# Key rows of an attention unit loaded straight from SBUF in place of a scratch in DRAM

## The chip, the cores and the metric

One core of one Trainium2 chip. The metric is the device time of one execution in microseconds (us), from its first to its last instruction and what lies around it; lower is better.

## The reference, cut to what matters

A small Perceiver: 2 batches of 128 tokens of width 128, two layers. Each layer has cross attention over 2048 context tokens (16 heads of 8 dimensions), self attention and a feed-forward step (the second is a mixture of experts). The change touches the cross attention alone:

```python
q = einsum('bfd,dnh->bfnh', layernorm(x), wq) * 8 ** -0.5
k = einsum('btd,dnh->btnh', ctx, wk)          # t = 2048, n = 16 heads, h = 8
v = einsum('btd,dnh->btnh', ctx, wv)
weights = softmax(einsum('btnh,bfnh->bnft', k, q) + bias)
x = x + einsum('bfnh,nhd->bfd', einsum('bnft,btnh->bfnh', weights, v), wo)
```

## The kernel before, in words

**Units.** Cross attention runs once a layer (`cross(l)`, l = 0, 1) over NN = 16 units. Unit n stands for heads 2p and 2p+1 of one batch (p = n % 8, batch n // 8). For a unit TensorE makes the scores twice: first with queries on the partitions (`a_head`, 4 steps w = 0 to 3, from which VectorE takes the row maxima at L672), then with keys on the partitions (`b_unit`, 8 steps, from which ScalarE makes the exponentials at L461), and then sums with the values (`pv_group`). `heads` (L1013) turns the sum of a unit with `sel_o`, a part of the weight block wB. While unit n is in its b steps (k = 0 to 3), the a steps of units n+1 and n+2 run between them: step w = 0 of unit n+2 stands in k = 2 of unit n (L1033).

**Keys.** The product is computed in bf16 parts that together have float32's accuracy. The keys of both batches lie in `kparts` (128 partitions = 16 heads x 8 dimensions; 3 parts; 4096 columns). ScalarE writes part 0 (L415), VectorE part 1 (L643), GpSimd part 2 (L313, semaphore `k_low`). A matmul of a unit wants each head's 8 rows of each part repeated (`K_TIMES` = 3, 2, 1 times) on 48 neighbouring partitions of `kpair[u]`, head a at partition 64a. `kpair` has U = 4 buffers; unit n uses buffer n % 4, and its load waits until unit n-4 has done its b steps (`b_done`, L254).

**How the rows get there.** SyncE's queue (SP) first stores the parts in `k_scratch` in DRAM, by halves of a batch (`store_k`, L238, three DMAs of 256 KB each, after the wait for `k_low`). Once both halves have landed (`k_stored`), `load_head` (L213) issues three DMAs for a head, of 96, 64 and 32 KB, so six for a unit, from `k_scratch` into `kpair`. The first head of unit 0 is issued by SP (L261), the second by ScalarE's queue (L547); all others by SP in the order of L262 to L290. The weight block wB is asked for behind unit 2 (L264). TensorE waits for it (`in_B`) ahead of the first b step (L1029). TensorE waits for the load of unit n ahead of its a step w = 0 (`k_loaded`, L967).

**What else is in SP's queue.** Between the units of layer 0: stores of batch 1's keys (L268), `biases` and `wC` (L270, L272); behind layer 0's units the block wM and the index-dependent weights (L275 to L281), and then layer 1's stores and loads. Layer 1's keys of batch 0 are made while layer 0's units 14 and 15 run (L463, L1019); before they overwrite `kparts`, ScalarE waits for `k_stored0` (L414) and GpSimd for `k_stored1` (L323).

Of the kernel before, what the change touches and what calls it, by code (L numbers as in the profile page):

```python
# [8 lines left out]
BF16 = mybir.dt.bfloat16  # L9
# [8 lines left out]
B = 2  # L18
H = 16
HD = P // H  # L20
SK = 2048
NP = H // 2
NN = NP * B
KB = SK // P
PARTS = 3

SLOTS = [(0, 0), (0, 1), (0, 2), (1, 0), (1, 1), (2, 0)]
K_TIMES = [sum(kp == part for kp, _ in SLOTS) for part in range(PARTS)]
K_LOADS = 2 * PARTS
K_BASE = [sum(K_TIMES[:part]) * HD for part in range(PARTS)]  # L30
HR = len(SLOTS) * HD
HOFF = 64
# [5 lines left out]
U = 4  # L38
# [31 lines left out]
def perceiver_kernel(nc, packA, packB, packC, packR, packM, ffnW, ffnb, mask, ctxT, selq_d, rep_d, out):  # L70
    with ExitStack() as ctx:
        def sb(name, shape, dt=F32):
            return ctx.enter_context(nc.sbuf_tensor(name, shape, dt))
# [3 lines left out]
        def S(name):  # L77
            if name not in sems:
                sems[name] = ctx.enter_context(nc.semaphore(name))
            return sems[name]  # L80

        bank = ctx.enter_context(nc.psum_tensor("bank", [P, 8, 512], F32))
        kscr = nc.dram_tensor("k_scratch", (2, B, PARTS, H, HD, SK), BF16, kind="Internal").ap()

        wA = sb("wA", [P, PK_A_W])
        wB = sb("wB", [P, PK_B_W])
        wC = sb("wC", [64, PK_C_W])
# [9 lines left out]
        kparts = sb("kparts", [P, PARTS, B * SK], BF16)  # L97
# [4 lines left out]
        kpair = [sb(f"kpair{i}", [P, SK], BF16) for i in range(U)]  # L102
# [104 lines left out]
        def k_bank(l, c):  # L207
            return K1_BANK[c] if l else 4 + c
# [1 line left out]
        def v_bank(l, c):  # L210
            return 7 - c % 2 if l else 2 + c % 2

        def load_head(eng, l, p, b, u, a):  # L213

            for kp in range(PARTS):
                times = K_TIMES[kp]
                row = a * HOFF + K_BASE[kp]
                src = kscr[l, b, kp, p * 2 + a:p * 2 + a + 1, :, :].rearrange("h d t -> (h d) t")
                src = src.unsqueeze(1).to_broadcast([HD, times, SK])
                eng.dma_start(kpair[u][row:row + times * HD, :], src).then_inc(S(f"k_loaded{u}"), 16)  # L220

        block = ctx.enter_context(nc.Block())


        @block.sync
        def _(sp):
            sp.dma_start(wA[:, 0:PK_A1_W], packA[:, 0:PK_A1_W]).then_inc(S("in_A"), 16)
            sp.dma_start(ctxT_s[:, 0:1024], ctxT[:, 0:1024]).then_inc(S("in_ctx0"), 16)
            sp.dma_start(wA[:, PK_A1_W:PK_A_W], packA[:, PK_A1_W:PK_A_W]).then_inc(S("in_A2"), 16)
            sp.dma_start(ctxT_s[:, 1024:2048], ctxT[:, 1024:2048]).then_inc(S("in_ctx1"), 16)  # L230
            sp.dma_start(selq[:, :].bitcast(U16), selq_d).then_inc(S("in_selq"), 16)
            for c in range(2, 4):
                sp.dma_start(ctxT_s[:, c * 1024:(c + 1) * 1024], ctxT[:, c * 1024:(c + 1) * 1024]) \
                    .then_inc(S(f"in_ctx{c}"), 16)
            for b in range(B):
                sp.dma_start(mask_s[:, b, :], mask[b, 0, :, :]).then_inc(S(f"in_mask{b}"), 16)

            def store_k(l, b, half):  # L238

                sp.wait_ge(S("k_low"), 8 * l + 4 * b + 2 * half + 2)  # L240
                t = half * SK // 2
                for kp in range(PARTS):
                    sp.dma_start(kscr[l, b, kp, :, :, t:t + SK // 2],
                                 kparts[:, kp, b * SK + t:b * SK + t + SK // 2]).then_inc(S(f"k_stored{b}"), 16)

            def load_k(l, p, b, u):
                for a in range(2):
                    load_head(sp, l, p, b, u, a)

            def cross_k(l, n):  # L250
                if n % NP == 0:
                    sp.wait_ge(S(f"k_stored{n // NP}"), 16 * 2 * PARTS * (l + 1))
                if l or n >= U:
                    sp.wait_ge(S("b_done"), 8 * (NN * l + n - U + 1))  # L254
                load_k(l, n % NP, n // NP, n % U)

            for half in range(2):
                store_k(0, 0, half)
            sp.wait_ge(S("k_stored0"), 16 * 2 * PARTS)
            sp.wait_ge(S("k_ones"), U)  # L260
            load_head(sp, 0, 0, 0, 0, 0)  # L261
            for n in range(1, 3):  # L262
                cross_k(0, n)
            sp.dma_start(wB[:, :], packB).then_inc(S("in_B"), 16)  # L264
            for n in range(3, 6):
                cross_k(0, n)
            for half in range(2):
                store_k(0, 1, half)  # L268
                cross_k(0, 6 + half)
            sp.dma_start(biases[:, :, :].rearrange("p k d -> p (k d)"),  # L270
                         packR[0:1, PK_R["bo1"]:PK_R["bo1"] + 3 * P].to_broadcast([P, 3 * P])).then_inc(S("in_bias"), 16)
            sp.dma_start(wC[:, :], packC).then_inc(S("in_C"), 16)  # L272
            for n in range(8, NN):
                cross_k(0, n)
            sp.dma_start(wM[:, :], packM).then_inc(S("in_M"), 16)  # L275
            sp.dma_start(rep[:, :].bitcast(U16), rep_d).then_inc(S("in_M"), 16)

            sp.wait_ge(S("idx"), 1)
            idx = sp.value_load(gidx[0:1, 0:1], min_val=0, max_val=7)
            sp.dma_start(wsel[:, :], ffnW[bass.ds(idx, 1), :, :]).then_inc(S("in_sel"), 16)  # L280
            sp.dma_start(bsel[:, :], ffnb[bass.ds(idx, 1), :].to_broadcast([P, P])).then_inc(S("in_sel"), 16)  # L281
            for half in range(2):
                store_k(1, 0, half)
            for n in range(6):
                cross_k(1, n)
            for half in range(2):
                store_k(1, 1, half)
                cross_k(1, 6 + half)
            for n in range(8, NN):
                cross_k(1, n)  # L290
            sp.wait_ge(S("y_ready"), 2)
            sp.dma_start(out.rearrange("b t d -> t b d"), x).then_inc(S("out_done"), 16)
            sp.wait_ge(S("out_done"), 16)
# [3 lines left out]
        def _(pool):  # L297
# [18 lines left out]
            def split_k(l, i):  # L316

                cols = slice((4 + i) * 512, (5 + i) * 512)
                done = 3 * (4 * l + i)
                pool.wait_ge(S("k_staged"), 4 * l + i + 1)  # L320
                pool.wait_ge(S("k_low"), 8 * l + 4 + i)
                if l and i == 0:
                    pool.wait_ge(S("k_stored1"), 16 * 2 * PARTS)  # L323
                pool.tensor_copy(kparts[:, 0, cols], s_sb[:, i, :]).then_inc(S("k_pool"), 1)
                pool.wait_ge(S("k_pool"), done + 1)
                pool.tensor_tensor(k_rest[i][:, :], s_sb[:, i, :], kparts[:, 0, cols], ALU.subtract) \
                    .then_inc(S("k_pool"), 1)
                pool.wait_ge(S("k_pool"), done + 2)
                pool.tensor_copy(kparts[:, 1, cols], k_rest[i][:, :]).then_inc(S("k_pool"), 1)
                pool.wait_ge(S("k_pool"), done + 3)  # L330
                pool.tensor_tensor(kparts[:, 2, cols], k_rest[i][:, :], kparts[:, 1, cols], ALU.subtract) \
                    .then_inc(S("k_low"), 1)
# [66 lines left out]
        def _(act):  # L399
# [8 lines left out]
            def copy(dst, src, scale=1.0):  # L408
                return act.activation(dst, src, ACT.Copy, scale=scale)  # L409

            def prep_k(l, c):
                act.wait_ge(S("k_proj"), 4 * l + c + 1)
                if l and c == 0:
                    act.wait_ge(S("k_stored0"), 16 * 2 * PARTS)  # L414
                copy(kparts[:, 0, c * 512:(c + 1) * 512], bank[:, k_bank(l, c), :]).then_inc(S("k_high"), 1)  # L415

            def stage_k(l, i):
# [121 lines left out]
            for c in range(4):  # L539
# [2 lines left out]
            act.wait_ge(S("in_mask1"), 16)  # L542
            act.activation(s_sb[:, 0:4, :].rearrange("p w n -> p (w n)"), mask_s[:, 1, :], ACT.Abs,
                           accum_out=flag_f[:, 1:2]).then_inc(S("mask1_sum"), 1)
            act.wait_ge(S("k_stored0"), 16 * 2 * PARTS)
            act.wait_ge(S("k_ones"), U)
            load_head(act, 0, 0, 0, 0, 1)  # L547
            cross(0)
            for c in range(2):
                prep_v(1, c)  # L550
# [344 lines left out]
        def _(pe):  # L895
            T = nc.tensor

            def mm(out_, lhsT, rhs, start=True, stop=True, **kw):
                return T.matmul(out_, lhsT=lhsT, rhs=rhs, start=start, stop=stop, **kw)  # L899
# [54 lines left out]
            def cross(l, masked):  # L954
                g0 = NN * l
# [56 lines left out]

                def heads(n):  # L1013

                    pe.wait_ge(S("o_taken"), g0 + n + 1)
                    mm(heads_ps(n // NP)[:, n % NP * 2:n % NP * 2 + 2, :], o_sb[n % 2][:, :], sel_o) \
                        .then_inc(S("o_heads"), 1)
# [8 lines left out]
                    if 1 <= i < 5:  # L1026
                        ramp_k(l, i - 1)
                put_exp(0)
                if l == 0:  # L1029
                    pe.wait_ge(S("in_B"), 16)  # L1030
                for n in range(NN):
                    for k in range(4):
                        an, aw = (n + 1, 2 + k) if k < 2 else (n + 2, k - 2)  # L1033
# [290 lines left out]
```

## Time and profile before

| | us |
|---|---|
| median of 3 runs | 343.84 (343.32 to 346.15) |
| the profiled execution: its own time | 342.32 |
| the profiled execution: span of its instructions | 340.5 |

The profile is of one execution. Engines: PE is TensorE (PEld its weight loads), DVE VectorE, ACT ScalarE, POOL GpSimd, SP SyncE; a q behind a name is that engine's queue of DMA issues. L899 is the helper through which nearly all matmuls go, so its groups are told apart by tiles. `bank<-kpair,q_rows` are a steps, `bank<-q_exp,kpair` are b steps.

### The profile page before, as it was taken

To read this page: it belongs to the slowest core of one execution; us is meant where nothing else is said; L and a number is where in the kernel's file an instruction comes from. 1 tells how busy PE (TensorE), PEld (TensorE's weight loads), DVE (VectorE), ACT (ScalarE), POOL (GpSimd) and SP (SyncE) were. 2 spreads that over 40 slices of the span, in tenths; PEclk is the share of its full clock that TensorE was granted. 3 is DMA by queue.
4 is the path that set the end of the run, shared out by engine and by line. 5 is a ranking of instruction groups with operands and counts; after the bars stand their busy time and mean duration, and the time that the engine had idled before them with its cause. 6 is when DMAs were issued, how large, how long until landed. Compare 5 with 4: busy or idle time off the path is not lost.

```text
span 340.5 us, 9877 instructions
## 1 busy us (share of the span) xinstructions
PE 290.4 (85%) x4098; PEld 189.1 (56%) x4098; DVE 241.7 (71%) x393; ACT 219.1 (64%) x447; POOL 85.9 (25%) x155
## 2 busy tenths in 40 slices
PE   7809899999999997888648899999999984956796
PEld 5602576666766644735412576666666652433655
DVE  4936878888999925567547878888999903694572
ACT  4653788888898873176212788888898880473141
POOL 5500765000000024083000765000000000570033
PEclk9956999999999998797856999999999996999599
DMA  7944226421223504330000026321222000000000
GB/s 240 411 169 142 63 77 221 135 76 55 89 67 104 213 2 185 93 93 2 0 2 0 3 71 214 112 76 54 88 70 76 3 4 0 1 1 2 0 0 17
DMA packets 10544, 27.49 MB, mean 81 GB/s; under 512 B 2193, under 2 KB 3153, under 8 KB 10114
## 3 DMA queue, kind: packets, MB, share of 16 engines
q1 hardware_dynamic: 10424, 26.64, 23.5%
q8 instruction: 34, 0.56, 0.7%
q10 hardware_dynamic: 74, 0.20, 0.2%
q14 instruction: 12, 0.10, 0.1%
HBM read 20.41 MB, written 6.42 MB: 79 GB/s over the span
## 4 chain that ended last, share of the span: by engine, by line
PE 71%; DVE 11%; issue 5%; ACT 4%; SPq 3%; POOL 3%; DMA 3%; DVEq 0%; POOLq 0%
PE bank L899 67%; SPq L220 3%; PE bank L1113 2%; DMA wB<-in_packB 2%; DVE s_mx L744 1%; DMA k_scratch<-kparts 1%; DVE s_sb L750 1%; DVE kparts L643 1%; POOL y L307 1%; ACT probs L461 1%; PE bank L933 1%; DVE k_rest L640 1%; DVE mx L672 1%; POOL s_sb L353 1%; DVE mask_s L755 1%
## 5 line engine op out<-in xcount | busy, mean ns | idle before, releaser
L672 DVE TENSOR_REDUCE mx<-bank 128x2 f32<-128x1024 f32 x128 | 154.5, 1224 | 30.2 <-PE bank L899 28.1
L461 ACT ACTIVATE probs<-bank 128x512 f32<-128x512 f32 x256 | 139.3, 594 | 14.2 <-PE bank L899 8.7
L899 PE MATMUL bank<-q_exp,kpair 64*128 64x128 bf16 x1024 | 84.2, 217 | 1.4 <-DMA wB<-in_packB 0.8
L899 PE MATMUL bank<-kpair,q_rows 64*128 64x512 bf16 x256 | 74.4, 392 | 8.7 <-DMA kpair<-k_scratch 7.2
L899 PE MATMUL bank<-probs,v_all 128*9 128x128 f32 x2048 | 79.9, 274 | 1.1 <-ACT probs L461 1.0
L899 PEld LDWEIGHTS bank<-q_exp,kpair 64*128 64x128 bf16 x1024 | 55.2, 94 | 31.0 <-issue 17.6
L899 PEld LDWEIGHTS bank<-probs,v_all 128*9 128x9 f32 x2048 | 43.2, 90 | 15.5 <-ACT probs L461 4.0
L342 POOL CAST m_rows<-negm 128x2 bf16<-128x2 f32 x32 | 6.2, 193 | 160.5 <-DVE negm L679 160.5
L899 PEld LDWEIGHTS bank<-kpair,q_rows 64*128 64x128 bf16 x256 | 22.7, 94 | 18.0 <-issue 13.3
L409 ACT ACTIVATE s_sb<-bank 128x512 f32<-128x512 f32 x24 | 14.2, 593 | 21.5 <-PE bank L899 21.5
L409 ACT ACTIVATE v_all<-bank 128x256 f32<-128x256 f32 (+1 forms) x26 | 11.8, 454 | 9.7 <-PE bank L899 9.7
L353 POOL TENSOR_SCALAR_AFFINE_SELECT s_sb<-s_sb 128x512 f32<-128x512 f32 x16 | 12.7, 806 | 16.0 <-ACT s_sb L409 16.0
L1113 PE MATMUL bank<-wA,s_sb 128*128 128x128 f32 x64 | 11.3, 303 | 5.6 <-DVE mask_s L755 4.9
L899 PE MATMUL bank<-v_all 128*128 128x512 f32 x32 | 14.9, 597 | 0.7 <-DVE v_all L738 0.6
L409 ACT ACTIVATE o_sb<-bank 128x128 f32<-128x128 f32 x32 | 8.9, 278 | 9.8 <-PE bank L899 9.8
L744 DVE TENSOR_REDUCE s_mx<-s_sb 128x4 f32<-128x512 f32 x16 | 10.6, 684 | 6.1 <-POOL s_sb L353 5.9
L1113 PEld LDWEIGHTS bank<-wA,s_sb 128*128 128x128 f32 x64 | 7.5, 151 | 12.3 <-ACT s_sb L501 10.6
L307 POOL TENSOR_TENSOR y<-ve,mhalf 128x2 f32<-128x2 f32 x6 | 4.2, 697 | 40.2 <-DVE ve L622 40.2
L501 ACT ACTIVATE s_sb<-s_sb 128x512 f32<-128x512 f32 x16 | 10.0, 628 | 6.2 <-POOL s_sb L365 4.7
L933 PE MATMUL bank<-wA,xn 128*128 128x128 f32 x12 | 3.6, 385 | 11.9 <-DVE xn L631 11.9
L409 ACT ACTIVATE xnT<-bank 128x256 f32<-128x256 f32 x6 | 2.3, 383 | 17.4 <-PE bank L933 17.4
L899 PE MATMUL bank<-wB,o_sb 128*128 128x18 f32 x64 | 12.7, 274 | 0.9 <-ACT o_sb L409 0.8
(193 smaller groups left out, 375.2 us busy)
## 6 DMA issues: line engine op xcount, KB each, us to landing
k_scratch<-kparts SPq DMA_DIRECT2D x24, 256.0 KB, 2.8
kpair<-k_scratch SPq DMA_DIRECT2D x63, 96.0 KB
kpair<-k_scratch SPq DMA_DIRECT2D x63, 64.0 KB
ctxT_s<-in_ctxT SPq DMA_DIRECT2D x4, 512.0 KB, 6.2
mask_s<-in_mask SPq DMA_DIRECT2D x2, 1024.0 KB, 10.4
kpair<-k_scratch SPq DMA_DIRECT2D x63, 32.0 KB
wM<-in_packM SPq DMA_DIRECT2D x1, 1728.0 KB, 6.9
wB<-in_packB SPq DMA_DIRECT2D x1, 662.0 KB, 5.5
```

Of the source, the lines that this page charges most:

```text
L220: eng.dma_start(kpair[u][row:row + times * HD, :], src).then_inc(S(f"k_loaded{u}"), 16)
L307: pool.tensor_tensor(y0[:, :], ve[:, :], mhalf[:, :], ALU.pow).then_inc(S(f"{ph}_y0"), 1)
L342: pool.tensor_copy(m3[:, :, HR], negm[n % 2][:, :]).then_inc(S("m_high"), 1)
L353: pool.affine_select(out=v, in_=v, compare_op=ALU.is_ge, fill=(-BIG if l == 0 else -10000.0), base=0, pattern=[[0, 4], [-1, P]], channel_m ...
L409: return act.activation(dst, src, ACT.Copy, scale=scale)
L461: act.activation(probs[:, j % 4, :], bank[:, 4 + j % 2, :], ACT.Exp).then_inc(S("exp_done"), 1)
L501: act.activation(s_sb[:, w, :], s_sb[:, w, :], ACT.Exp).then_inc(S("s_exp"), 1)
L672: V.tensor_reduce(mx[n % 2][:, w, :], bank[:, 2 * (w % 2):2 * (w % 2) + 2, :], AX.X, ALU.max) \
L744: V.tensor_reduce(s_mx[:, w, :], s_sb[:, w, :].rearrange("p (h k) -> p h k", h=4), AX.X, ALU.max) \
L899: return T.matmul(out_, lhsT=lhsT, rhs=rhs, start=start, stop=stop, **kw)
L933: last = T.transpose(bank[:, 0, b * P:(b + 1) * P], xn[:, b, :], ident)
L1113: last = T.transpose(bank[:, w % 2, h * P:(h + 1) * P], s_sb[:, w, h * P:(h + 1) * P], ident)
```

## The change

`k_scratch`, `store_k` and `load_head` go. `load_k` issues the six DMAs of a unit itself, all on SP, with `kparts` in SBUF as their source: for each head and part 8 neighbouring partitions of 4096 bytes each, repeated 3, 2 or 1 times. The first load of a batch waits for `k_low` directly. ScalarE issues no load any more. The waits for `k_stored` ahead of layer 1's writes to `kparts` go. wB is asked for behind unit 1, and TensorE waits for it at the first `heads`. Buffers, other waits and all arithmetic stay.

```diff
-        kscr = nc.dram_tensor("k_scratch", (2, B, PARTS, H, HD, SK), BF16, kind="Internal").ap()
...
-            def store_k(l, b, half):
...
-            def load_k(l, p, b, u):
+            def load_k(p, b, u):
+
                 for a in range(2):
-                    load_head(sp, l, p, b, u, a)
+                    h = (2 * p + a) * HD
+                    for kp in range(PARTS):
+                        times = K_TIMES[kp]
+                        row = a * HOFF + K_BASE[kp]
+                        src = kparts[h:h + HD, kp, b * SK:(b + 1) * SK].unsqueeze(1).to_broadcast([HD, times, SK])
+                        sp.dma_start(kpair[u][row:row + times * HD, :], src).then_inc(S(f"k_loaded{u}"), 16)
 
             def cross_k(l, n):
                 if n % NP == 0:
-                    sp.wait_ge(S(f"k_stored{n // NP}"), 16 * 2 * PARTS * (l + 1))
+                    sp.wait_ge(S("k_low"), 8 * l + 4 * (n // NP) + 4)
                 if l or n >= U:
                     sp.wait_ge(S("b_done"), 8 * (NN * l + n - U + 1))
-                load_k(l, n % NP, n // NP, n % U)
-
-            for half in range(2):
-                store_k(0, 0, half)
-            sp.wait_ge(S("k_stored0"), 16 * 2 * PARTS)
+                load_k(n % NP, n // NP, n % U)
+
             sp.wait_ge(S("k_ones"), U)
-            load_head(sp, 0, 0, 0, 0, 0)
-            for n in range(1, 3):
+            for n in range(2):
                 cross_k(0, n)
             sp.dma_start(wB[:, :], packB).then_inc(S("in_B"), 16)
-            for n in range(3, 6):
+            for n in range(2, 8):
                 cross_k(0, n)
-            for half in range(2):
-                store_k(0, 1, half)
-                cross_k(0, 6 + half)
...
-            for half in range(2):
-                store_k(1, 0, half)
-            for n in range(6):
-                cross_k(1, n)
-            for half in range(2):
-                store_k(1, 1, half)
-                cross_k(1, 6 + half)
-            for n in range(8, NN):
+            for n in range(NN):
                 cross_k(1, n)
...
-                if l and i == 0:
-                    pool.wait_ge(S("k_stored1"), 16 * 2 * PARTS)
...
-                if l and c == 0:
-                    act.wait_ge(S("k_stored0"), 16 * 2 * PARTS)
...
-            act.wait_ge(S("k_stored0"), 16 * 2 * PARTS)
-            act.wait_ge(S("k_ones"), U)
-            load_head(act, 0, 0, 0, 0, 1)
...
                 def heads(n):
 
+                    if g0 + n == 0:
+                        pe.wait_ge(S("in_B"), 16)
...
-                if l == 0:
-                    pe.wait_ge(S("in_B"), 16)
```

## Rows read from the trace of the kernel before

**Rows 1.** The page, section 4: the chain that ended last, by engine and line.
```profile
PE 71%; DVE 11%; issue 5%; ACT 4%; SPq 3%; POOL 3%; DMA 3%; DVEq 0%; POOLq 0%
```
**Rows 2.** The chain in order of time (start us, us, what), layer 0's units.
```profile
36.54 3.71 PE bank L899 x60
40.45 5.91 PE bank L899 x105
...
109.18 5.33 PE bank L899 x101
```
**Rows 3.** The same chain ahead of layer 0's first unit.
```profile
14.36 1.16 POOL kparts L313
15.54 0.32 SPq L243
...
16.75 3.71 DMA k_scratch<-kparts
20.48 0.83 SPq L220
...
22.87 0.68 SPq L220
...
26.68 0.46 SPq L220
```
**Rows 4.** Timeline of that start: start us, us, instruction, idle before and its releaser.
```profile
19.21 1.27 DVE L667 CAST q_rows<-bank 128x512 bf16<-128x512 f32 x2
...
22.52 1.09 ACT L409 ACTIVATE q_rows<-bank 128x512 bf16<-128x512 f32 x2 [3.90 <-issue]
...
26.26 1.04 PE L899 MATMUL bank<-kpair,q_rows 64*128 64x512 bf16 x4 [7.16 <-DMA kpair<-k_scratch]
...
35.80 0.28 ACT L409 ACTIVATE q_exp<-bank 128x128 bf16<-128x128 f32 x1 [0.64 <-PE bank L899]
...
36.54 0.23 PE L899 MATMUL bank<-q_exp,kpair 64*128 64x128 bf16 x1 [0.77 <-DMA wB<-in_packB]
...
39.00 0.39 PE L899 MATMUL bank<-kpair,q_rows 64*128 64x512 bf16 x1
```
**Rows 5.** The page, section 6: DMA issues, KB each, us from issue to landing.
```profile
kpair<-k_scratch SPq DMA_DIRECT2D x63, 96.0 KB
...
wB<-in_packB SPq DMA_DIRECT2D x1, 662.0 KB, 5.5
wA<-in_packA SPq DMA_DIRECT2D x1, 256.0 KB, 2.8
```
**Rows 6.** Windows: stretch us, busy of five engines, PEclk, DMA share, GB/s.
```profile
10.00:15.00 5.00, 4.91 (x36) 4.09 (x34) 4.86 (x8) 3.35 (x8) 3.92 (x4) 1.00 1.01 422
...
26.00:29.00 3.00, 2.74 (x6) 0.66 (x6) 2.10 (x2) 0.62 (x2) 0.00 (x0) 0.50 0.29 90
...
35.40:36.60 1.20, 0.35 (x4) 0.18 (x5) 0.72 (x1) 0.28 (x1) 1.12 (x3) 1.00 0.46 120
...
72.00:78.00 6.00, 5.90 (x116) 4.16 (x114) 4.98 (x6) 5.17 (x12) 0.40 (x2) 1.00 0.24 70
```
**Rows 7.** Timeline of SP: unit 4's load starts as unit 0 ends, in both layers.
```profile
41.35 9.31 SPq L220 DMA_DIRECT2D kpair<-k_scratch  x11
...
59.38 3.83 SPq L220 DMA_DIRECT2D kpair<-k_scratch  x6
...
194.61 10.66 SPq L220 DMA_DIRECT2D kpair<-k_scratch  x12
```
**Rows 8.** Timeline of PE: first a steps of unit 15; of layer 1's 0, 4, 15.
```profile
113.35 0.39 PE L899 MATMUL bank<-kpair,q_rows 64*128 64x512 bf16 x1
...
180.12 1.04 PE L899 MATMUL bank<-kpair,q_rows 64*128 64x512 bf16 x4 [1.51 <-ACT q_rows L409]
...
204.47 0.39 PE L899 MATMUL bank<-kpair,q_rows 64*128 64x512 bf16 x1
...
266.60 0.39 PE L899 MATMUL bank<-kpair,q_rows 64*128 64x512 bf16 x1
```

More of the change, by code:

```diff
@@ L211, in v_bank @@
             return 7 - c % 2 if l else 2 + c % 2
[L213 to L220, printed above, removed]
         block = ctx.enter_context(nc.Block())
@@ L236, in _ @@
                 sp.dma_start(mask_s[:, b, :], mask[b, 0, :, :]).then_inc(S(f"in_mask{b}"), 16)
-            def store_k(l, b, half):
[L240 to L244, printed above, removed]
-            def load_k(l, p, b, u):
-                for a in range(2):
-                    load_head(sp, l, p, b, u, a)
+            def load_k(p, b, u):
+                for a in range(2):
+                    h = (2 * p + a) * HD
[4 more added lines that the diff above has]
+                        sp.dma_start(kpair[u][row:row + times * HD, :], src).then_inc(S(f"k_loaded{u}"), 16)
             def cross_k(l, n):
                 if n % NP == 0:
-                    sp.wait_ge(S(f"k_stored{n // NP}"), 16 * 2 * PARTS * (l + 1))
+                    sp.wait_ge(S("k_low"), 8 * l + 4 * (n // NP) + 4)
                 if l or n >= U:
                     sp.wait_ge(S("b_done"), 8 * (NN * l + n - U + 1))
-                load_k(l, n % NP, n // NP, n % U)
-            for half in range(2):
-                store_k(0, 0, half)
-            sp.wait_ge(S("k_stored0"), 16 * 2 * PARTS)
+                load_k(n % NP, n // NP, n % U)
             sp.wait_ge(S("k_ones"), U)
-            load_head(sp, 0, 0, 0, 0, 0)
-            for n in range(1, 3):
+            for n in range(2):
                 cross_k(0, n)
             sp.dma_start(wB[:, :], packB).then_inc(S("in_B"), 16)
-            for n in range(3, 6):
+            for n in range(2, 8):
                 cross_k(0, n)
-            for half in range(2):
-                store_k(0, 1, half)
-                cross_k(0, 6 + half)
             sp.dma_start(biases[:, :, :].rearrange("p k d -> p (k d)"),
```

## The prediction

> **What bounds the kernel now.** I read the page's chain first: TensorE holds 71% of it, queues and DMAs 3% each [rows 1]. The chain in order of time shows where. Through each layer's 16 units it is TensorE without a gap: 6.01 us from one unit to the next while batch 0 runs (36.54 to 40.45 is the first part of unit 0, then 5.91 us pieces, seven of them), and 5.33 us a piece in batch 1 [rows 2]. The windows say the same: 5.90 of 6.00 us busy, with DMA at a share of 0.24 and 70 GB/s [rows 6]. So the loads of the units cost nothing now; they are cover. The one place where the scratch shows is layer 0's start [rows 3]: the last third part of batch 0 is ready at 15.52, the stores land at 20.46, six loads follow on two queues, and the first a step begins at 26.26 after TensorE has waited 7.16 us for it [rows 4]. The first b step, at 36.54, waited for wB for its last 0.77 us; q_exp was there at 36.08 [rows 4], so 0.46 us of that is wB's alone.
>
> **Part 1, the stores go (layer 0's start).** SP's first load is issued at 15.54, not 20.48: 4.9 us earlier. Six issues by SP alone take 4.3 us (from 22.87 to the end of the issue at 26.68) [rows 3], where two queues took 2.4. A DMA's own time outside its bytes I take from the 256 KB load of wA: 2.8 us less 0.6 at 422 GB/s, so 2.2 us [rows 5, 6]. If nothing but issue limits the loads, the last one (issued at 15.54 + 4.3 - 0.46 = 19.4) lands at 21.6 and the first a step moves from 26.26 to 21.6. Everything else it needs is there: VectorE's q_rows end at 20.48, and ScalarE's, which now stand behind its three issues at 22.52, move ahead by some 3 us [rows 4]. From the first a step to q_exp were 9.8 us and stay so. wB, asked for at 15.54 + 8.6 = 24.1 with 5.5 to land [rows 5], is there before the first heads, some 8 us into the units, so that wait costs nothing. First b step 21.6 + 9.8 = 31.4 against 36.54: a gain of 5.1 us. This is the whole of what can be won; in layer 1 the first a step, at 180.12, is released by ScalarE's q_rows and not by a load [rows 8]: its stores and first loads lie beside the self attention and feed-forward work ahead of it, and the waits for k_stored are met before they are asked.
>
> **Part 2, the source moves (every unit).** A unit moves 2 x (96 + 64 + 32) KB = 393 thousand bytes [rows 5]. It now reads them from eight neighbouring partitions of SBUF a head, where DRAM gave them before. No row shows such a read, so I bound it. At the fast end issue limits it, 3.8 us a unit [rows 7], below TensorE's pace. At the slow end: 16 engines at share 1.01 moved 422 GB/s from or to 128 partitions, so 26.4 GB/s for eight partitions [rows 6]; if eight neighbours have one such path, a unit takes 14.9 us. Between them stands a row. At 35.40 to 36.60 unit 3's load runs with its DMAs queued behind wB: share 0.46, so 7.4 engines busy without a pause, and yet 120 GB/s, 16 a busy engine against 26.4 [rows 6]. Reading isn't new there, so I put that down to writing: a head's three parts go to 24, 16 and 8 neighbouring partitions, with bytes in that same proportion. If eight neighbours take r GB/s, each part needs the same time, the head 98.3/r, and 196.6 thousand bytes at 120 GB/s give r = 60. Paths are whole things; 60 is 2.3 of 26.4, and the window starts with some writes still held in buffers, so I take two paths, 52.8 GB/s for eight neighbouring partitions. All eight reading engines sit on one head at a time, and the two heads of a unit follow each other: T = 393 / 52.8 = 7.45 us a unit. With the raw 60 it is 6.55.
>
> By the Trainium skill, SBUF: State Buffer, the section on the DMA port swizzle, four neighbouring partitions share a port, so eight that begin at a multiple of eight lie on two of 16 ports, at some 27 GB/s each. That makes 7.23 us a unit, and the sum below 382 in place of 388, as an estimate; this case's 120 GB/s [rows 6] is on its side for writes, and no run here shows it for reads yet.
>
> **What 7.45 us a unit costs.** The queue is first in, first out, and never empties: load n+4 is asked for when unit n ends, over 5 us before load n+3 is through. Layer 0: unit 15's rows land at 15.54 + 2.2 + 16T + 2.3, where 2.3 is wB (678 thousand bytes at 422 GB/s, 1.6), biases and wC (295 thousand, 0.7). TensorE wanted them at 113.35 [rows 8]. Late by 16T - 93.3 = 25.9 us. The early start is in this sum and is eaten by it: unit 0 lands at 25.2, so the first a step comes 1 us earlier, but unit 2 lands at 41.7, where it is wanted at 25.2 + 9.8 + 2.5 = 37.5 (2.5 from the first b step to the a step at 39.00 [rows 4]). From there each unit waits for its rows. Layer 1: units 0 to 3 are in place before it starts; unit 4 is asked for at 194.61 [rows 7] and lands at 194.6 + 2.2 + T = 204.3, wanted at 204.47 [rows 8]; unit 15 lands at 196.8 + 12T, wanted at 266.60: late by 12T - 69.8 = 19.6 us. Sum 28T - 163.1 = 45.5 us. The profiled execution had 342.3 (span 340.5 and 1.8 around it): 342.3 + 45.5 = 387.8. It stood 1.5 under the median of the runs, so 389. With T = 6.55 the sum is 20.3 and the time 364.
>
> **Other waits.** SP at its waits for b_done holds back only later loads, biases and wC, none of them wanted before 130 us. in_B at heads holds TensorE alone, and wB has landed 10 us earlier. TensorE's granted clock was 1.00 (2.4 GHz) with 98% busy; with pauses of 1.4 to 2.1 us a unit it could fall to 0.50, as in 26.00 to 29.00, after a long wait [rows 6]. I cost that at nothing, since 5.9 us of work in 7.45 leave it busy for 80%; the price would be some us a unit.
>
> **Rival A, faster: reads aren't bound by neighbouring partitions.** For it: the slowed window is one of writes and of 1.2 us, a busy engine can be one that waits for DRAM, and reads may have a wider way. It decides where T is under 5.8 (163.1/28). With three paths or more T is 5.0 or less, issue covers most of it, and part 1 is all: 342.3 - 5.1 = 337.2, so 339 by the median; with T near 5 the first load lands 1.1 us later, 340. By the Trainium skill's summary on the same SBUF page, transfers inside SBUF go by the fabric's 436 GB/s: by it a unit would be 0.9 us of bytes and the time 339, as an estimate; no row shows such a rate for a few partitions.
>
> **Rival B, little change: between the two.** T from 5.6 to 6.2, if a read is held by four engines' pace at a time and not by two whole paths. Layer 0 and 1 lose 0 to 10 us, less the start's gain; 343 to 352. Against it: no whole number of paths gives it.
>
> **Rival C, much slower: one path for eight neighbours.** T = 14.9: 28T - 163 = 254 us, near 600. Against it: the window would have shown 53 GB/s for a head's mean, and showed 120.
>
> **How the numbers follow.** A measurement of this kernel tells about 1% from no change. Forecast (T from 6.4 to 7.8, 360 to 400, its own range) 0.57; rival A 0.33, of which a third stays within 1%, since a landing 2 us later leaves less than 3.4 us of gain; rival B 0.07, a third of it within 1%; rival C 0.03. Slower 0.57 + 0.05 + 0.03 = 0.65, same 0.11 + 0.02 = 0.13, faster 0.22. The two big cases have opposite signs, so the range must hold both: 337 to 398.
>
> **What would show it.** Right: from unit 2 on, TensorE's idle time before bank<-kpair,q_rows is released by DMA kpair<-kparts, once a unit, 1.4 to 2.1 us; units 7.2 to 7.5 us apart in the chain; layer 1 with four units at the old pace and then the same; DMA share in the units above 0.45 at 50 to 60 GB/s. The first a step at about 25. Wrong: units at 6.01 and 5.34 us with the a step at 21 to 22 is rival A; a wait at the first heads for wB, or the clock at 0.50 in the units, is a term I set to nothing.

## The result, and the profile after

The changed kernel takes 366.5 us, median of ten runs (363.5 to 369.9); the kernel before took 343.6 beside it (341.5 to 346.7, ten runs). The ratio is 1.066, with a 95% interval of 1.062 to 1.071. The forecast was 389, slower: the sign was right, but the 22.9 us lost are half of the 45.5 forecast. The profiled execution took 364.7 with a span (from the first to the last instruction) of 363.0; before, 342.3 and 340.5.

The page of the changed kernel, section 4 (shares of the chain that ended last) and one group of section 5 (busy time, mean ns of one, then the idle time before and what ended it):

```profile
PE 47%; SPq 18%; DMA 13%; DVE 10%; issue 5%; ACT 4%; POOL 3%; DVEq 0%; POOLq 0%
...
L865 PE MATMUL bank<-kpair,q_rows 64*128 64x512 bf16 x256 | 69.6, 393 | 25.1 <-DMA kpair<-kparts 23.6
```

TensorE held 71% of the chain before [rows 1]. It now holds 47%, and the loads of the key rows, which lay hidden behind TensorE's work, hold 31 between their issue (SPq) and their transfer (DMA). 23.6 us of TensorE's idle time end with such a load; 7.2 of them are the first wait, which was there before too.

The chain of the changed kernel in order of time (start us, us, what), ahead of the units, in layer 0's units and at the ends of both layers' units:

```profile
40.64 4.16 DMA kpair<-kparts
...
44.85 4.82 PE bank L865 x81
...
81.56 4.45 DMA kpair<-kparts
...
86.05 4.45 PE bank L865 x81
90.50 0.56 SPq L235
...
95.29 4.15 DMA kpair<-kparts
...
99.49 4.45 PE bank L865 x81
...
112.66 4.45 PE bank L865 x81
...
125.67 4.39 PE bank L865 x78
130.09 1.24 DVE mx L638
...
202.20 3.72 PE bank L865 x60
...
206.11 5.91 PE bank L865 x105
...
292.56 1.24 DVE mx L638
```

Each lap of this chain (4.45 us of TensorE, some 5 of issues, some 4 of transfer) stands for two units. From 86.05 to 125.67 three laps, six units, take 39.62 us: 6.60 a unit, where TensorE alone needed 6.01 [rows 2]. The last row maxima of layer 0 (`DVE mx`) start at 130.09. Before they did at 117.83, as this line of its chain says, with the two that stand for layer 1:

```profile
117.83 1.24 DVE mx L672
...
189.80 3.72 PE bank L899 x60
...
271.09 1.24 DVE mx L672
```

So layer 0 is 12.3 us late. From the first part of layer 1's unit 0 to its last row maxima were 81.3 us (189.80 to 271.09) and are now 90.4 (202.20 to 292.56): 9.1 more. The stretch between the layers adds 0.1 and the tail 1.0, together the 22.5 by which the span grew. Layer 1 starts its units at the old pace of 5.91 a piece, at 206.11, since four units' rows are in place. It falls behind later: the first rows that TensorE waits for there are those of unit 8.

```profile
241.94 0.39 PE L865 MATMUL bank<-kpair,q_rows 64*128 64x512 bf16 x2 [0.47 <-DMA kpair<-kparts]
```

The same kernel's windows (us; busy time of PE, PEld, DVE, ACT and POOL with instructions; granted clock, DMA share, GB/s):

```profile
72.00:78.00 6.00, 5.20 (x96) 3.58 (x90) 4.38 (x5) 4.88 (x11) 0.40 (x2) 1.00 0.51 64
84.00:90.00 6.00, 5.21 (x105) 3.43 (x104) 4.60 (x5) 4.83 (x11) 0.40 (x2) 1.00 0.48 60
...
88.50:92.00 3.50, 3.20 (x62) 2.21 (x58) 3.28 (x4) 3.01 (x7) 0.05 (x1) 1.00 0.47 52
92.50:93.00 0.50, 0.00 (x0) 0.00 (x0) 0.00 (x0) 0.00 (x0) 0.00 (x0) 1.00 0.73 139
```

A unit's bytes are the same as before, and the DMA engines are busy twice as long for fewer bytes a second: share 0.51 at 64 GB/s against 0.24 at 70 [rows 6]. A share of 0.5 of 16 is as much as eight engines busy all the time, at 8 GB/s each. The last two lines look closer: 52 GB/s for 3.5 us, and soon after a short burst of 139. In windows of half a microsecond such peaks (82 to 139) come at 92.5, 95.0, 99.0, 102.0, 105.0, 108.5 and 112.0, in the mean 3.25 us apart; half of the 6.60 us of a unit, one head, is 3.3. The timeline shows the start:

```profile
25.95 1.04 PE L865 MATMUL bank<-kpair,q_rows 64*128 64x512 bf16 x4 [7.20 <-DMA kpair<-kparts]
...
35.43 0.23 PE L865 MATMUL bank<-q_exp,kpair 64*128 64x128 bf16 x1 [0.37 <-ACT q_exp L380]
```

The first a step comes 0.3 us earlier than before, the first b step 1.1, and wB isn't waited for. One row more, of SP's issues (ns, min/median/max), after and before:

```profile
L235 SPq DMA_DIRECT2D kpair<-kparts x192: 674/1054/1840, 15.0 to 283.6; - x192
```

```profile
L220 SPq DMA_DIRECT2D kpair<-k_scratch x189: 267/661/1429, 20.5 to 261.3; - x189
```

### The profile page after: what moved, and what is told of

Same layout as the page of the kernel before. It is cut to its first block, busy times and chain, and to the rows that moved or that the text cites. A ratio compares the mean times of both kernels' runs of the same rounds, so it can differ in the third digit from the quotient of the medians.

```text
span 363.0 us, 9852 instructions
## 1 busy us (share of the span) xinstructions
PE 296.2 (82%) x4098; PEld 190.1 (52%) x4098; DVE 241.9 (67%) x393; ACT 221.7 (61%) x447; POOL 85.9 (24%) x155
## 4 chain that ended last, share of the span: by engine, by line
PE 47%; SPq 18%; DMA 13%; DVE 10%; issue 5%; ACT 4%; POOL 3%; DVEq 0%; POOLq 0%
PE bank L865 43%; SPq L235 18%; DMA kpair<-kparts 13%; PE bank L1079 2%; DVE s_mx L710 1%; DVE s_sb L716 1%; DVE kparts L609 1%; POOL y L280 1%; ACT probs L430 1%; PE bank L899 1%; DVE k_rest L606 1%; DVE mx L638 1%; POOL s_sb L324 1%; DVE mask_s L721 1%; POOL s_sb L336 0%
## 5 line engine op out<-in xcount | busy, mean ns | idle before, releaser
L430 ACT ACTIVATE probs<-bank 128x512 f32<-128x512 f32 x256 | 141.8, 595 | 30.4 <-PE bank L865 25.0
L865 PE MATMUL bank<-kpair,q_rows 64*128 64x512 bf16 x256 | 69.6, 393 | 25.1 <-DMA kpair<-kparts 23.6
L865 PE MATMUL bank<-q_exp,kpair 64*128 64x128 bf16 x1024 | 87.7, 217 | 1.0 <-ACT q_exp L380 0.7
L865 PEld LDWEIGHTS bank<-q_exp,kpair 64*128 64x128 bf16 x1024 | 57.0, 94 | 33.4 <-issue 17.6
L865 PEld LDWEIGHTS bank<-kpair,q_rows 64*128 64x128 bf16 x256 | 20.6, 93 | 38.1 <-DMA kpair<-kparts 20.2
L380 ACT ACTIVATE s_sb<-bank 128x512 f32<-128x512 f32 x24 | 14.2, 593 | 25.5 <-PE bank L865 25.5
L1079 PE MATMUL bank<-wA,s_sb 128*128 128x128 f32 x64 | 11.2, 301 | 5.6 <-DVE mask_s L721 4.9
```

Of the source, the lines that this page charges most:

```text
L430: act.activation(probs[:, j % 4, :], bank[:, 4 + j % 2, :], ACT.Exp).then_inc(S("exp_done"), 1)
L1079: last = T.transpose(bank[:, w % 2, h * P:(h + 1) * P], s_sb[:, w, h * P:(h + 1) * P], ident)
```

## The experiments

Theory N: reading eight neighbouring partitions is what is slow. If so, the same bytes from the same SBUF tile, with a head's eight rows spread out, must run at the old pace. The order of the key dimensions over partitions is free: it is that of the columns of the key weights.

**1. A head's rows four partitions apart: eight groups of four neighbours.**

```diff
-                    h = (2 * p + a) * HD
+                    h = 2 * p + a
+                    r0 = 32 * (h // 4) + h % 4
...
-                        src = kparts[h:h + HD, kp, b * SK:(b + 1) * SK].unsqueeze(1).to_broadcast([HD, times, SK])
+                        src = kparts[r0:r0 + 4 * (HD - 1) + 1:4, kp, b * SK:(b + 1) * SK]
+                        src = src.unsqueeze(1).to_broadcast([HD, times, SK])
...
+            key_order[32 * (h // 4) + h % 4 + 4 * d] = h * HD + d
```

> The changed kernel, with the columns of the key weights in another order, so that a head's eight key rows lie four partitions apart and not on eight neighbours. Bytes, number of DMAs and engines in use stay. Theory N (four neighbouring partitions share one path of some 26 to 32 GB/s for reads, so a head's rows had two paths): with eight paths a unit's loads take no more than their issue, 3.8 to 4.3 us; SP's issues fall from 1.05 us in the mean to 0.66; no wait for rows inside the units, which stand 6.01 and 5.33 us apart again; first a step at 21 to 22; span 337 to 338, ratio to the kernel before 0.985 to 0.99. Rival I (a load with SBUF as its source costs SP and the engines more, whatever partitions it reads): nothing changes, span 363, ratio 1.066.

Measured: 340.98 us, ratio 0.993 (0.990 to 0.996), span 341.3. The whole loss is gone. Its window, its issues and its first a step:

```profile
72.00:78.00 6.00, 5.90 (x117) 4.16 (x113) 5.00 (x5) 5.16 (x12) 0.40 (x2) 1.00 0.19 71
```

```profile
L237 SPq DMA_DIRECT2D kpair<-kparts x192: 647/684/1972, 14.4 to 258.9; - x192
```

```profile
19.29 1.27 DVE L635 CAST q_rows<-bank 128x512 bf16<-128x512 f32 x2
...
25.62 1.04 PE L867 MATMUL bank<-kpair,q_rows 64*128 64x512 bf16 x4 [6.45 <-issue]
```

Share 0.19 at 71 GB/s is 23 GB/s a busy engine, near the 26.4 of [rows 6]. The partitions written are those of the changed kernel, so the slow side is the reading. SyncE's issue is back at 684 ns, so its 1054 went with the slow loads in its queue. The ratio is a little above the 0.985 to 0.99 expected, and the first a step is what missed: its rows and q_rows are there, no DMA releases it, and it comes at 25.62 and not at 21 to 22.

**2. Two partitions apart: four groups of four neighbours.** As 1, with `r0 = 16 * (h // 2) + h % 2` and a step of 2.

> As the run with eight groups, but a head's rows lie two partitions apart: two rows in each group of four neighbours, four groups for a head. Theory N: each of the eight engines shares its path with one other and not with three, so a unit takes half of the changed kernel's 6.5 us, 3.3 us, still under the time of its issues: span within 1 us of the run with eight groups, ratio 0.985 to 0.995, but a DMA share in the units between that run's and the changed kernel's 0.48, about 0.30. Rival I: span 363, ratio 1.066. If paths were eight partitions wide, this run would stay near the changed kernel.

Measured: 339.32 us, ratio 0.986 (0.980 to 0.992), span 337.7. That is 3.6 us of span under kernel 1, where within 1 was expected; but kernel 1's profile is of its longest execution, and by the medians the two are 1.7 apart.

Its window:

```profile
72.00:78.00 6.00, 5.90 (x120) 4.15 (x116) 4.98 (x6) 5.17 (x12) 0.40 (x2) 1.00 0.32 71
```

71 GB/s over 0.32 of 16 is 13.9 a busy engine. So a busy engine moves 8 GB/s with a head in two groups of four neighbours, 13.9 in four and 23.4 in eight: twice the groups, nearly twice the rate. Four groups already hide the loads. These runs don't show that the group is four wide. Counted in groups of eight, a head's rows stood in one, then two, then four, and the rates would fit as well; so what I expected of paths eight partitions wide, that this run would stay near the changed kernel, was wrong. Groups of two or of sixteen don't fit. That the width is four rests on the Trainium skill, as cited further down.

**3. wB's part alone, on the kernel before.**

```diff
+                    if g0 + n == 0:
+                        pe.wait_ge(S("in_B"), 16)
...
-            for n in range(1, 3):
+            for n in range(1, 2):
                 cross_k(0, n)
             sp.dma_start(wB[:, :], packB).then_inc(S("in_B"), 16)
```

> The kernel before with the wB part of the change alone: wB asked for behind unit 1, waited for at the first heads. The prediction's sum: the first b step no longer waits 0.46 us for wB; unit 2's rows come some 2 us later and are still in time. Span 340.0, ratio 0.998 to 1.000. If asking for wB ahead of unit 2 cost something, unit 2's first a step would wait for its rows and the ratio would be above 1.002.

Measured: 341.78 us, ratio 0.997 (0.994 to 1.000), span 338.5. The first b step comes at 34.96, released by ScalarE's q_exp. The span is that of its quickest execution; the ratio says a gain of about 1 us, not told apart from none.

**4. The source's part alone: the changed kernel with wB where it was.**

```diff
-            for n in range(2):
+            for n in range(3):
                 cross_k(0, n)
             sp.dma_start(wB[:, :], packB).then_inc(S("in_B"), 16)
...
+                if l == 0:
+                    pe.wait_ge(S("in_B"), 16)
```

> The changed kernel with wB where it was: asked for behind unit 2, waited for ahead of the first b step. With loads at 6.5 us a unit wB is asked for 6.5 us later and lands near 40, so the first b step comes at 40 and not at 35.4. Theory of the first in, first out queue: the rows of unit 15 arrive as before, so the late start is made up at the units that would have waited anyway, and the span grows by 0 to 1.5 us (363 to 364.5, ratio 1.066 to 1.071). Rival: a later unit 0 delays unit 4's load and all behind it, and the whole 4.5 us stay: span 367.5, ratio 1.08.

Measured: 369.21 us, ratio 1.077 (1.072 to 1.083), span 365.8: above what the theory expected, and nearer to the rival's 1.08.

Its first b step in the timeline, and two of its windows:

```profile
40.09 0.28 PE L865 MATMUL bank<-q_exp,kpair 64*128 64x128 bf16 x1 [5.53 <-DMA wB<-in_packB]
```

```profile
42.00:48.00 6.00, 5.60 (x96) 3.86 (x94) 4.70 (x6) 4.64 (x10) 2.93 (x6) 0.89 0.19 24
...
84.00:90.00 6.00, 6.00 (x94) 4.22 (x86) 3.83 (x4) 3.91 (x9) 0.00 (x0) 0.72 0.49 64
```

wB, queued behind three slow loads, holds the first b step for 5.5 us; it comes 4.7 later than in the changed kernel. I had thought that later waits would swallow this. But unit 4's load waits until unit 0's b steps are done, so the late start shifts the loads too. The windows show the gap: from 42 to 48 the DMA share is 0.19, where it is 0.49 in the stretches that follow, so the reading loses about 6 x (0.49 - 0.19) / 0.49 = 3.7 us. What the loads lose there never comes back, and layer 0's last row maxima start 3.6 us later (133.72 against 130.09). The granted clock of 0.72 from 84 to 90 costs nothing beside it: the loads go on at 64 GB/s. With a slow source the early wB is worth 2.8 us of span; with the scratch as the source, about 1 (experiment 3).

**5. More bytes: the third part of each head loaded once more, into rows that nothing reads.**

```diff
-K_LOADS = 2 * PARTS
+K_LOADS = 2 * (PARTS + 1)
...
+                        if kp == 2:
+                            row = a * HOFF + 56
+                            sp.dma_start(kpair[u][row:row + HD, :], src).then_inc(S(f"k_loaded{u}"), 16)
```

> The changed kernel with one more load for each head: the 32 KB of its third part once more, into eight rows of kpair that no query row reads, so the results stay. A unit reads 448 KB and not 384, seven sixths. If the loads set the pace (theory N), a unit goes from 6.5 us to 7.6, and by the prediction's formula (28 us for each us a unit takes) the span grows by some 30 us, to 393, ratio 1.15. If the pace were set by something else, such as the wake-up of SP after b_done, it would grow by less than 5 us.

Measured: 408.76 us, ratio 1.190 (1.182 to 1.199), span 407.6. The chain and one window:

```profile
91.72 6.25 PE bank L868 x84
...
107.64 6.90 PE bank L868 x102
```

```profile
72.00:78.00 6.00, 4.56 (x72) 2.50 (x61) 2.90 (x4) 3.19 (x7) 0.40 (x2) 0.72 0.47 59
```

Two units in 15.92 us: T = 7.96, where the bytes alone (7/6 of 6.6) gave 7.7. Over more units T is 8.08: the rows of units 8 and 15 of layer 0 come at 91.72 and 148.31. The prediction's formula, 28T - 163.1, makes 63.1 of 8.08. Between the marks used above, layer 0's units are 34.9 us late (row maxima at 152.72) and layer 1's lose 27.7, together 62.6. The span grew by 67.1; the other 4.5 lie between the layers (1.1) and behind layer 1's units (3.4). In this kernel the granted clock was 0.72 in five of the twelve stretches of 6 us from 42 to 114, and 1.00 in all of them in the changed kernel. But the DMA share was much the same in both (0.46 to 0.50 here and 0.47 to 0.51 there, in all stretches but one), so the DMA engines stood idle no longer for a slower TensorE. Why T is above 7.7 is open, and so is whether the clock makes up the rest. What the run shows is that a sixth more bytes puts over a fifth on the pace of the units: the reads set it.

**6. The same bytes, DMAs and partitions, the heads in turn.**

```diff
-                for a in range(2):
-                    h = (2 * p + a) * HD
-                    for kp in range(PARTS):
+                for kp in range(PARTS):
+                    for a in range(2):
+                        h = (2 * p + a) * HD
```

> The changed kernel with the six loads of a unit in another order: part 0 of head 0, part 0 of head 1, part 1 of head 0, and so on. The same bytes, DMAs and partitions. Two paths of 26.4 GB/s give 7.45 us a unit, and 6.5 were measured. Theory O: the difference is overlap; where the loads pass from one head to the next, the engines that are ahead already read from the other head's paths. Five such places in a unit in place of one, and one more between units, give more overlap: a unit in 4.5 to 6 us, span 340 to 356, ratio 1.00 to 1.045. Rival P: a path simply gives 30 to 32 GB/s: the order changes nothing, 6.5 us a unit, span 363, ratio 1.066.

Measured: 340.85 us, ratio 0.992 (0.988 to 0.996), span 340.7. Nothing but the order of six DMAs takes the loss away, and more fully than expected.

Its window, and SyncE's first issues in the timeline:

```profile
72.00:78.00 6.00, 5.91 (x124) 4.15 (x116) 4.99 (x6) 5.17 (x12) 0.40 (x2) 1.00 0.39 70
```

```profile
15.42 10.43 SPq L235 DMA_DIRECT2D kpair<-kparts  x12
```

Two units' loads are issued in 10.43 us, 5.2 a unit, and TensorE's pieces are again 5.91 us long in batch 0 and 5.33 in batch 1, with no wait for rows: T is at most 5.33. A busy engine moves 11.2 GB/s (70 over 0.39 of 16) where it moved 8. So DMAs that follow each other in the queue do run beside each other when the partitions that they read differ, and T isn't the sum over the heads. The order changes the writes too, since the two heads go to partitions 64 apart; but experiment 1, with the writes in the old order, shows that these did not hold the pace.

**7. Kernel 1 without TensorE's branch on the mask flag.** Its first a step hung on nothing in view but the `If` ahead of the units. The wait for the flag is not it: in kernel 1 TensorE's queue reads the flag at 19.4, in 0.5 us. What is left out here is the path that adds a mask. The row is of kernel 1:

```profile
L1149 PEldq TENSOR_LOAD <-flag_i x1: 488/488/488, 19.4 to 19.4; - x1
```

```diff
-            entries = pe.value_load(flag_i[0:1, 0:1], min_val=0, max_val=P * B * SK)
-            with pe.If(entries > 0):
-                cross(0, True)
-            with pe.Else():
-                cross(0, False)
+            cross(0, False)
```

> The kernel of the eight-groups run without TensorE's branch on the mask's flag: it goes straight into the path for an all-zero mask (the path that adds a mask is left out; the flag is still computed). With eight groups the first unit's rows were all there at 20.7 us and the q rows at 20.5, and yet TensorE's first a step came at 25.6, after 6.45 us in which it waited for nothing that the profile shows. Theory F: that time is the branch, with the loading of the code behind it. Without it the first a step comes at 21 to 22 and the span is 4 us shorter, 334 to 337, ratio 0.975 to 0.985. Rival R: the rows of the last part land later than the semaphores suggest or the wait lies elsewhere: first a step at 25 again and the ratio of the eight-groups run, 0.993.

Measured: 337.79 us, ratio 0.985 (0.980 to 0.990), span 336.3.

Its first a step in the timeline:

```profile
21.32 1.04 PE L867 MATMUL bank<-kpair,q_rows 64*128 64x512 bf16 x4 [2.94 <-DMA kpair<-kparts]
```

Now the rows do release the first a step, at 21.32, and the first b step comes at 31.48 against 34.41 in kernel 1.

**8. The kernel before without that branch** (the same edit).

> The kernel before without TensorE's branch on the mask's flag (the path that adds a mask is left out). In it the rows of unit 0 land at 26.3 us. If they alone set the start, as the prediction has it, nothing changes: first a step at 26, ratio 0.998 to 1.002. If the branch costs time in this kernel too, the first a step comes earlier than the profile of the kernel before shows.

Measured: 343.03 us, ratio 1.002 (0.998 to 1.005), span 340.2.

Its first a step in the timeline:

```profile
26.38 1.04 PE L899 MATMUL bank<-kpair,q_rows 64*128 64x512 bf16 x4 [7.45 <-DMA kpair<-k_scratch]
```

There the scratch's round trip set the start and the branch lay beside it. The one covered the other.

**9. Four groups and the heads in turn** (2 and 6 together).

> Key rows of a head two partitions apart (four groups), and the loads of a unit with the heads in turn. Theory: with four groups the loads are bound by their issue already, and the start by TensorE's branch and the loading of code behind it, so the order adds nothing: first a step at 24 to 25.5, span 337 to 340, ratio 0.985 to 0.992, the same as with four groups alone. Rival: writes into kpair, which go to neighbouring partitions as before, are the next limit of the first unit, and the order relieves them: ratio at least 0.004 under that of four groups alone.

Measured: 339.3 us, ratio 0.990 (0.985 to 0.995), span 341.1. No more than either alone. Its first a step, again released by no DMA, came later than the 24 to 25.5 expected:

```profile
26.93 1.04 PE L867 MATMUL bank<-kpair,q_rows 64*128 64x512 bf16 x4 [6.79 <-issue]
```

**10. Kernel 2 once more, to narrow its interval.**

> The kernel of the four-groups run again, in five rounds, to narrow its interval (0.9797 to 0.9921 from four runs) and to stand beside the run with the heads in turn on the same chip. Expected from its first profile: ratio 0.986 to 0.991, since only the first unit's start can differ from the eight-groups run (0.993) and that start, at 24 to 25.6 us, is set by the branch in both.

Measured: 340.38 us, ratio 0.992 (0.987 to 0.996), span 339.6; its first four runs had given 0.986. Kernels 1, 2, 6 and 9, which keep all of the computation, beat the changed kernel, and the kernel before by about 1% (0.986 to 0.993, every interval below 1); among them nothing is told apart.

## Why the prediction was right in sign and half wrong in size

**The mechanism held.** Loads of eight neighbouring partitions became the pace (experiments 1 and 2 remove the slowness by the partitions alone, 5 adds to it by bytes); waits once a unit, released by the load, from unit 3 on in layer 0 (44.85), where unit 2 was forecast; layer 1 at the old pace first, for eight units and not four. The waits were shorter than the 1.4 to 2.1 us forecast: 0.2 to 0.5 in batch 0, and 0.7 to 1.3 in batch 1 but for one of 1.83. The queue was less full than I had it: unit 11's load is asked for at 90.50, 2.5 us before unit 10's is through (93.03), and not over 5. With a DMA share of 0.49 from 84 to 120, eight engines had little idle time all the same. Rival A needed T under 5.8, and T was 6.6; with the rows spread or the heads in turn the loads are hidden, as it had them.

**The term that was mis-sized is T.** The row [rows 6] gave r = 60 GB/s for a head. I said that paths are whole things and rounded it down to two of 26.4, 52.8, so T = 7.45. The chain measured 6.60, that is 393 / 6.60 = 59.6 GB/s, and the windows 60 to 64: the raw reading, with its T of 6.55. With 6.60 the formulas hold term by term: layer 0, 16T - 93.3 = 12.3, measured 12.3; layer 1, 12T - 69.8 = 9.4, measured 9.1. The sum is 21.7, and the time 365.5 by the median. I counted the two heads as strictly one behind the other, and that is the step that failed: at each change of head the next one's reads already run on other partitions. The windows of the result bear this out. Inside a head the rate is 52 GB/s, the two paths of my model (52.8); once a head there is a burst of 82 to 139, more than two such paths carry. Experiment 6 shows the same overlap by making more of it. That the bursts account for all of the step from 7.45 to 6.60 is argued.

**The raw 60 came out right in part by luck.** I had it from a window of loads from DRAM and put its 16 GB/s a busy engine down to the writing. Experiment 1 speaks against that. It has the same writes, and its loads pile up behind wB in the same way, and a busy engine moved 24.8 GB/s (143 over 0.36 of 16):

```profile
31.00:32.00 1.00, 1.00 (x4) 0.39 (x4) 0.85 (x2) 0.54 (x1) 0.00 (x0) 1.00 0.36 143
```

So that window says nothing sure about eight neighbouring partitions, neither written nor read, and nothing in the record explains why its 60 lies so near the 59.6 of the reads.

By the Trainium skill, SBUF: State Buffer, the section on the DMA port swizzle, four neighbouring partitions share one port of some 27 GB/s, so a head stood on two ports, on four in experiment 2 and on eight in experiment 1. The traces agree with it for reads, inside a head (52 GB/s on two ports) and in experiment 2 (13.9 GB/s a busy engine; with eight of them busy at once that would be 27.8 for each of four ports, an estimate); in experiment 1 a busy engine moved 23.4. But the 7.23 us a unit that the prediction worked out from it, as an estimate, is above the measured 6.60, as my 7.45 is. The same page's section on issuing two DMAs to hit both halves says that two DMAs serialize, with 6% gained, measured on tiles at partitions 0 and 64; experiment 6 went otherwise for small DMAs one behind the other, ratio 1.066 to 0.992 by their order, and the measurement decides.

**Part 1 rested on a cover that I didn't see.** I counted 21.6 for the first a step if the rows are early, and 5.1 us of gain, as Rival A's price. With early rows it came at 24.28 to 26.93 (experiments 1, 2, 6, 9 and 10), behind the branch. The trace of before could not name the branch, but its cover was TensorE's 7.16 us of idle time [rows 4], of which I asked only what ended it and not what else lay in it. Without the branch it is 21.32, as counted. So Rival A's 5.1 us were too many: with the branch the first b step came 1.7 to 2.9 us earlier than before in four of those profiles, and 0.3 later in the fifth (36.86, experiment 9); without it 5.1 (31.48). By the medians, 339.3 to 341.0, they gain 2 to 5 us on the kernel before. For the forecast itself it made no difference: unit 0's rows land late there (25.95 measured, 25.2 forecast).

**wB** was right: no wait, and 0.46 us counted, with 3 showing about 1 and its interval reaching no change. What I hadn't priced is what leaving it in place would have cost once the source is slow (experiment 4).

**The clock** stayed 1.00 in the units of the profiled execution, as I set it. That execution had the highest mean granted clock of the twelve (0.925); the others had 0.897 to 0.920, and where they lost it isn't shown. At 8.08 us a unit (experiment 5) there are stretches at 0.72. With the T that I forecast, 7.45, between the two, the zero was less safe than I wrote.

## What to carry to other kernels

Before a load is moved from DRAM to SBUF, count over how many groups of four partitions its source is spread, and not only its bytes: two groups gave 60 GB/s, and spreading them cost only a new order of the weights' columns. Whole paths gave the rate inside one load (52 GB/s); for a row of loads, ask in addition what overlaps where one ends and the next begins. A long wait hides all that comes before it: ask what the engine has still to do in it (here a branch) before the whole wait is booked as gain.

## What the runs showed of the hardware

- The order of six DMAs in one queue decides whether they run beside each other: 6.60 us a unit with each head's three together, 5.33 or less with the heads in turn, same partitions and bytes.
- SyncE's issue of a DMA took a median of 1054 ns with the loads backed up and 684 without (experiment 1). A slow transfer shows in the chain as SPq: of the 31% that the loads hold there, 18 stand under the issue.
- TensorE's branch on a loaded value cost 4.3 us at the first a step behind it (25.62 against 21.32) and 2.9 at the first b step; with the branch that step came anywhere from 24.28 to 26.93. The value was read at 19.4, so the wait for it isn't the cost. What the time goes into wasn't settled.
- TensorE was busy 5.2 of 6 us in the changed kernel's windows (72 to 78, 84 to 90) at a granted clock of 1.00 (2.4 GHz); in experiment 5, with more waiting, it was 0.72 in five of twelve stretches, a mean of the two levels. Why experiment 5's T grew by 1.48 where bytes gave 1.10 is open.
